# Graph attention: the eleven rounds of the main loop written out on TensorE, ScalarE and VectorE

### What is the reference?

```python
e = attn_src[:, src_idx] + attn_dst[:, dst_idx]
e = jnp.where(e >= 0, e, NEG_SLOPE * e)
e = e * edge_weight[None, :]
e_exp = jnp.exp(e - jnp.max(e))
denom = jax.ops.segment_sum(e_exp.T, dst_idx, num_segments=num_nodes).T
alpha = e_exp / (denom[:, dst_idx] + 1e-10)
msg = h[:, src_idx] * alpha[..., None]
out = jax.vmap(lambda m: jax.ops.segment_sum(m, dst_idx, num_segments=num_nodes))(msg)
```

### What does the change do?

The loop over ten rounds becomes ten copies of its body, on three engines; the round number in them is a constant and not a register. The instructions that do the work, their order and their semaphores stay.

```diff
@@ tensor
-            with pe.Fori(0, ASTEPS - 1) as i:
+            for i in range(ASTEPS - 1):
                 body(i, False)
             body(ASTEPS - 1, True)
@@ scalar
-            with act.Fori(0, ASTEPS - 1) as i:
+            for i in range(ASTEPS - 1):
                 body(i, False)
             body(ASTEPS - 1, True)
@@ vector
-            with dve.Fori(0, ASTEPS - 1) as i:
+            for i in range(ASTEPS - 1):
                 body(i, False)
             body(ASTEPS - 1, True)
```

### Where does the old version spend its time?

The page is one execution under the profiler, slowest core; times in us unless marked ns, Lnnn a source line. Parts: engine busy times, 40 slices in busy tenths (PEclk is TensorE's granted clock), DMA queues, the critical chain, the costliest instruction groups (busy, mean ns, idle before and its releaser), DMA issues. The chain is left out here.

```text
span 5210.2 us, 79730 instructions
## 1 busy us (share of the span) xinstructions
PE 3677.4 (71%) x22693; PEld 2854.2 (55%) x22694; DVE 2397.3 (46%) x7724; ACT 1353.4 (26%) x3470; POOL 1731.4 (33%) x1822
## 2 busy tenths in 40 slices
PE   5410066665299999444566668879899877977988
PEld 2310044442188875233445556659788756856877
DVE  6930155556521120799545541244322354554672
ACT  0000245551022223355333323225322200100122
POOL 4777676661677740000677720000000000001010
PEclk6555577776579999555777768869899988988999
DMA  2000133331100013111555520027200023323310
GB/s 98 21 3 3 50 100 97 97 98 32 36 4 3 3 37 148 58 61 60 134 148 148 147 42 13 2 76 223 65 0 0 2 96 106 127 93 106 128 42 25
DMA packets 307157, 356.07 MB, mean 68 GB/s; under 512 B 224241, under 2 KB 255303, under 8 KB 305409
## 3 DMA queue, kind: packets, MB, share of 16 engines
q1 hardware_dynamic: 237312, 233.68, 14.2%
q0 software_dynamic: 69632, 119.86, 9.3%
HBM read 273.77 MB, written 100.96 MB: 72 GB/s over the span
## 5 line engine op out<-in xcount | busy, mean ns | idle before, releaser
L1027 POOL DMA_INDIRECT rows<-table,meta_src x440 | 416.7, 947 | 731.0 <-PEq L1096 597.2
L415 POOL DMA_INDIRECT slots_src<-meta_dst,row_src x440 | 432.7, 983 | 260.8 <-issue 133.7
L2187 PEld LDWEIGHTS ph<-yT,w 128*128 128x128 f32 x4048 | 488.0, 193 | 42.0 <-issue 32.8
L2187 PE MATMUL ph<-yT,w 128*128 (+1 forms) x4048 | 503.3, 278 | 8.1 <-ACTq L2218 4.4
L1027 POOL DMA_INDIRECT rows<-table,meta_dst x440 | 416.7, 947 | 192.4 <-issue 100.0
L2234 ACT ACTIVATE h<-ph,b 128x128 f32<-128x128 f32 x1000 | 285.9, 368 | 704.2 <-PE pm L2192 610.6
L415 POOL DMA_INDIRECT slots_dst<-pay,row_dst x416 | 401.5, 965 | 186.7 <-issue 126.4
L2265 DVE TENSOR_TENSOR hm<-h,pm 128x512 f32<-128x512 f32 x200 | 137.5, 687 | 632.5 <-ACT h L2234 632.5
L1090 PE MATMUL pacc<-rows,oh 128*128 128x256 f32 x880 | 300.9, 495 | 174.9 <-DMA rows<-table,meta_src 158.2
L1572 PE MATMUL po<-parts,block 128*128 128x256 f16 (+1 forms) x3750 | 417.7, 273 | 1.1 <-DVEq L1651 1.1
L2207 PE MATMUL po<-w,hm 128*128 128x256 f32 x1600 | 398.8, 392 | 0.8 <-DVE hm L2265 0.8
(11 more groups left out here) (430 smaller groups left out, 5996.8 us busy)
## 6 DMA issues: line engine op xcount, KB each, us to landing
block<-cells_src SPq DMA_DIRECT2D x75, 800.0 KB, 4.4
block<-cells_dst SPq DMA_DIRECT2D x50, 800.0 KB, 4.3
table<-row SPq DMA_DIRECT2D x25, 896.0 KB, 3.6
segments<-stage SPq DMA_DIRECT2D x163, 128.0 KB, 1.7
cells_src<-segments SPq DMA_DIRECT2D x652, 32.0 KB
cells_dst<-turned SPq DMA_DIRECT2D x25, 800.0 KB, 5.4
w<-in_f_w SPq DMA_DIRECT2D x4, 2048.0 KB, 9.6
rows<-table,meta_dst POOLq DMA_INDIRECT x440, 2.8
```

Source lines behind the costliest of these rows:

```text
L415: pool.indirect_dma_start(out=S.slots, out_offset=bass.IndirectOffsetOnAxis(ap=S.row[:, c:c + 1], axis=0), in_=pay[:, c, :], in_offset=Non ...
L1027: pool.indirect_dma_start(out=rows[:, slot, :], out_offset=None, in_=table, in_offset=bass.IndirectOffsetOnAxis(ap=idx[:, n, field:field + ...
L2187: mm = pe.matmul(ph[g % 2][:, j, :], w1[:, c, n * P:(n + 1) * P], k.yT[:, c, ds(t * P, P)], start=(c == 0), stop=(c == KC - 1))
```

### What were the times without the change?

| | |
|---|---|
| median of 3 runs | 5206.7 us (5205.6 to 5207.05) |
| profiled execution, its own time | 5211.98 us |
| its span | 5210.2 us |
| attention, first to last matmul of the summing line (L1797) | 652.2 to 1246.1 us |
| GpSimd's gathers of this stage, busy | 416.7 us, 440 of 947 ns |
| VectorE's adds (L1930) | 418 of 423 ns |
| TensorE's summing matmuls (L1797), busy | 313.8 us |

### Faster or slower?

The edit hardly moved the run time (-0.17%).

Written out, the kernel takes 5198.48 us (median of 20 runs, 5191.24 to 5204.8) against 5207.24 us (20 runs, 5204.63 to 5210.38): ratio 0.9983, 95% interval 0.9976 to 0.999, 8.8 us less. The profiled executions stand 16.7 us apart (5211.98 and 5195.27 us), more than the medians: the one of before is a slow one of its kind and the one of after a quick one.

The account below looks back on a forecast made before the run. The chain from VectorE to TensorE and back was taken as the bound, close to GpSimd's gather limit. 5206.7 us less some 10 for loop ends plus some 8 on the adds gave about 5205 us, 8 chances in 10 between 5178 and 5225.

Parts of the forecast that it names:

- GpSimd's gathers leave at most 45 us: GpSimd's 440 gathers, 1.25 us apart at best, start over 594.2 us; the VectorE-TensorE chain holds them back, at most 45 us gainable.
- the loop ends cost 5 to 14 us: At the first add of a round: removing the loop's head gives 0.5 to 1.4 us a round, 5 to 14 in all.
- The prediction's own other reading: At a round's first add: TensorE at its lower clock would explain the longer wait as well, and then nothing is gained.
- adds of the written-out form follow each other after 0.63 us and not 0.57: VectorE's adds, read from the last round: about ten adds a group are paced so, 0.6 us a group lost.
- the loads before tile 10 leave 0.2 us more idle: VectorE's address loads before tile 10: 3.04 us idle written out against 2.81 in the loop, 0.2 us more.
- 0.4 us of register work goes between the scores: Between the scores: some 0.4 us of register work saved, leaving the chain about 0.4 us a group longer.
- the remark that the address loads stay: The change removes loop ends and register arithmetic, while the ten address loads per half group stay; no size given.
- +8 for the rest: The chain, by slower adds and loads less register work, grows about 0.4 us a group, 8 us over twenty groups.

### Why was the prediction right in its outcome, and where its sum went wrong?

The change writes ten rounds of a loop out on three engines; the prediction was 5205 us, no measurable change. Measured were 5198.5 us, 8.8 less (ratio 0.9983): within 0.2%, but measurable, quicker by more than the uncertainty (0.9976 to 0.999). In each round there are two groups of 20 tiles; TensorE sums a tile by a matmul, VectorE adds it, and VectorE loads ten addresses into registers ahead of tiles 0 and 10. After tile 15 TensorE looks destinations up for a later group, and after tiles 12, 14, 16 and 18 VectorE multiplies rows by their weights. The main cause is the register instructions that the loop's round number needed ahead of waits and loads, on the chain of TensorE and VectorE: with all rounds written out and only the round number put back into a register, the kernel took 5210.4 us against 5210.0 for the kernel before, so the whole gain hangs on them and, within some 5 us, none on loop ends.

- *That GpSimd's gathers leave at most 45 us and the chain from VectorE to TensorE holds them back.* Right: the gathers, 945 ns each (947 before), drew together from 594.2 to 579.7 us as the chain's groups went from 27.33 to 26.66 us.
- *That the loop ends cost 5 to 14 us, read from a first add that waited 1.27 us in a new round and 0.73 in a round's second group.* This step failed. The two rows were taken the wrong way round: the add at 877.16 us that waited 0.73 us opens a round, and the one at 903.61 that waited 1.27 us is in its second group, as the branch back to the head of VectorE's loop in the kernel before shows, with the instruction behind it (ns, first and last start; the window is 850 to 905 us):

```profile
L1967 DVEq COMPARE_BRANCH  x1: 56/56/56, 875.0 to 875.0; - x1
L1967 DVEq FUSED_REGOPS  x1: 74/74/74, 875.3 to 875.3; - x1
```

  The loop end took 0.3 us while VectorE was at work on the last weighting and add of the round, until 876.43 us, so it was hidden. In the kernel before, 17 of 21 groups start with the longer wait, first and second ones of a round alike. The prediction's own other reading holds: TensorE at its lower clock, where the two passes ahead of that add take 1.23 us (granted clock 0.50 from 901.7 to 903.6 us) and not 0.70 (1.00 from 875.8 to 877.2), as these two timeline rows of the kernel before show:

```profile
876.23 0.70 PE L1797 MATMUL pacc<-rows,oh 128*128 128x260 f32 x2 [1.96 <-DVE rows L1915]
...
902.14 1.23 PE L1797 MATMUL pacc<-rows,oh 128*128 128x260 f32 x2 [1.88 <-DVE rows L1915]
```

  The Trainium skill, page "TensorE: Matmul & The Clock Gate", Part 1, has the two levels at 1.2 and 2.4 GHz; the granted clock of 0.50 and 1.00 agrees with that. Nor is the gain a matter of luck with the clock alone: with the register back in the written-out code 9 of 21 groups started at the higher clock, and the time was still that of before.
- *That adds of the written-out form follow each other after 0.63 us and not 0.57, which costs 0.6 us a group.* Right in size: 0.64 us a group. The prediction gave no cause; the traces show that written out, the wait for the add before stands one instruction further ahead of the add. Putting that wait last again, by a register instruction for the other one, with all else written out, brought 0.57 us back and the kernel to 5192.5 us, 17.5 us under the one before; so about half of what the change could have given was lost here.
- *That the loads before tile 10 leave 0.2 us more idle.* Wrong in sign: 2.61 us against 2.81, of which the load itself is 2.28 us in both; what went is register work beside it. The 3.04 us in the last round, which was written out already, were one gap of one group and no measure of the new form: the same group shows 2.61 us after the change.
- *That 0.4 us of register work goes between the scores.* Half of it: 0.15 us in the scores and 0.05 in the new top.
- *What the sum left out.* Register work around TensorE's destination lookup, which the prediction passed over with the remark that the address loads stay. They do, but the register instructions and register waits around them go: from the second to the third weighting of rows a group gains 0.57 us, 11 us over twenty groups, the largest gain of all. With TensorE alone written out that stretch shrank by 0.36 us and the kernel took 5202.6 us against 5208.3; with VectorE alone by 0.21 us, at no gain in all (5209.1 us), since the adds ate it. The wait at the start of a group, at the same clock, gave another 0.14 us.

Over twenty groups the measured parts are +13 us for the adds, -4 for the gap before tile 10, -4 for the scores and the new top, -11 for the lookups and -3 for the wait at the start of groups: about -9 us, where the prediction had -10 for loop ends and +8 for the rest. The sum came out near the time by luck: a loop-end term that is not there (10 us) stood in for register terms that were left out (14 us).

### What carries over to other kernels?

What an engine loop costs need not be its end; look for register instructions between a wait and the work that others wait for, above all on an engine whose idle time reads "issue". A piece of the kernel that already has the new form is good evidence for a steady rate (the adds) and poor evidence for a gap seen once in it. When a rewrite changes the form of waits, compare the rate of the shortest repeated step, and see which wait stands last ahead of the work: 0.07 us in some ten adds of each group took half of the gain.

### What did the runs show of the hardware?

- Register work does not show in busy time: VectorE's is 2397.3 us before and 2396.0 after, while a group lost 0.67 us. The Trainium skill, page "Perfetto Trace Analysis", section "Per-instruction lifecycle", has decoding and semaphore waits of a VectorE instruction outside the window that its slice shows; the trace agrees, as all of VectorE's change stands in gaps.
- Where the wait for the add before stands at the last instruction ahead of an add, adds start 0.57 us apart; where another instruction with a wait for TensorE follows it, 0.64 us. For these adds it paid to have the wait that ends last stand last, and the program with more instructions is the quicker one.
- A loop end that could not be seen with one round in the body (229 recorded instructions of VectorE, 0.3 us from the branch to the next instruction) held VectorE's next add back to 2.9 to 3.1 us with two rounds in it (453 instructions, 2.8 to 3.0 us).
- Written out, the kernel's 20 runs spread over 13.6 us against 5.8 for the 20 runs of the kernel before; but 33 other runs of that one spread over 11.5 us, so the difference is not shown. In the profiled executions 11 of 21 groups start at TensorE's higher clock after and 4 before; that this widens the spread is a guess.
